# Three PSUM banks for the scan's input products, one for the C times decay product

### Which function is being tuned?

```python
def step(h, inp):
    xt, dtt, bt, ct = inp
    dA = jnp.exp(A[None] * dtt[..., None])
    dB = dtt[..., None] * bt[:, None, :]
    h = dA * h + dB * xt[..., None]
    y = jnp.sum(h * ct[:, None, :], axis=-1)
    return (h, y)
```

### Which lines change?

The four banks that were two for input products (`bbank`) and two for C times decay (`cbank`) become three and one. Input products are made two groups ahead, behind the decay products of the same group. The C products of a group now wait until the copy of the group before has been made.

```diff
-        abank, cbank, bbank = bank[0], bank[1:3], [bank[3], misc]
+        abank, cbank, bbank = bank[0], bank[1], [bank[3], misc, bank[2]]
...
-        B_ORDER = [("B", 0, 0)] + [item for n in range(STEPS)
-                                   for item in ([("B", n + 1, 0)] if n + 1 < NG else []) + after_input(n)]
+        B_AHEAD = 2
+        B_ORDER = [("B", n, 0) for n in range(B_AHEAD)] + [
+            item for n in range(STEPS) for item in ([("B", n + B_AHEAD, 0)] if n + B_AHEAD < NG else []) + after_input(n)]
...
-        b_bank = [k % 2 if k <= b_at["B", NG - 1, 0] else 0 for k in range(len(B_ORDER))]
+        b_bank = [k % 3 if k <= b_at["B", NG - 1, 0] else 0 for k in range(len(B_ORDER))]
...
-                A(caslot(n_), cbank[n_ % 2][:, :], ACT.Copy).then_inc(ca_copied, 1)
+                A(caslot(n_), cbank[:, :], ACT.Copy).then_inc(ca_copied, 1)
...
-                wait(pe, ca_copied, n_ - 1)
+                wait(pe, ca_copied, n_)
...
-                    c_last = mm(cbank[n_ % 2][:, half], ac_table[LOW, cols], split_marks[:, 0, pairs_of(c)], start=True, stop=True)
+                    c_last = mm(cbank[:, half], ac_table[LOW, cols], split_marks[:, 0, pairs_of(c)], start=True, stop=True)
...
-                        expand_b(0, 0)
+                        for k in range(B_AHEAD):
+                            expand_b(0, k)
...
-                    if n_ + 1 < NG:
-                        expand_b(*divmod(n_ + 1, PG))
                     if n_ + 2 < NG:
                         expand_ac(*divmod(n_ + 2, PG))
+                    if n_ + B_AHEAD < NG:
+                        expand_b(*divmod(n_ + B_AHEAD, PG))
```

### What did one profiled run look like?

One profiled execution on the slowest core, in us unless ns is written; L12 is line 12 of the kernel. 1 busy time (PEld: TensorE's weight loads), 2 busy tenths in 40 slices (PEclk: granted clock), 3 DMA queues, 4 the chain that ended last, 5 costly groups with the idle time before them and its releaser, 6 DMA issues.

```text
span 917.6 us, 17820 instructions
## 1 busy us (share of the span) xinstructions
PE 702.3 (77%) x5348; PEld 453.6 (49%) x5349; DVE 589.1 (64%) x1148; ACT 472.0 (51%) x791; POOL 498.2 (54%) x426
## 2 busy tenths in 40 slices
PE   3143668785876768676785778799999999999992
PEld 1011123231322324123241556688888888888882
DVE  5998789878697886978879273665543333333330
ACT  3243346645546554565634827367755555555550
POOL 3377678855978879688796406342222333222222
PEclk9995569686877868778777898989999999999997
DMA  6999801201121121211201223355533333332222
GB/s 209 279 269 272 216 12 33 60 12 47 41 68 50 36 68 56 64 43 34 65 24 43 66 70 79 86 149 141 152 61 48 48 49 52 48 51 47 47 23 23
DMA packets 63984, 74.30 MB, mean 81 GB/s; under 512 B 5895, under 2 KB 57646, under 8 KB 63664
## 3 DMA queue, kind: packets, MB, share of 16 engines
q1 hardware_dynamic: 51632, 57.90, 22.8%
q0 software_dynamic: 12288, 15.58, 10.2%
HBM read 31.44 MB, written 43.52 MB: 82 GB/s over the span
## 4 chain that ended last, share of the span: by engine, by line
PE 59%; DVE 21%; ACT 8%; issue 8%; DMA 1%; SPq 1%; POOL 0%; POOLq 0%; ACTq 0%; DVEq 0%
PE bank L1792 6%; PE ybank L1711 6%; PE bank L1794 6%; PE bank L1793 6%; DVE weights L1224 5%; PE pre L1724 4%; PE pre L1817 3%; PE pre L1818 3%; PE pre L1816 3%; PE ybank L1816 3%; PE ybank L1817 3%; PE ybank L1818 3%; PE bank L1653 2%; ACT arena L866 2%; PE bank L1692 2%
## 5 line engine op out<-in xcount | busy, mean ns | idle before, releaser
L764 POOL DMA_INDIRECT out<-arena x64 | 102.8, 1606 | 227.5 <-DVE arena L1523 205.7
L742 POOL TENSOR_TENSOR weights<-weights,arena 128x512 f32<-128x512 f32 x128 | 181.9, 1422 | 44.3 <-DVE weights L1230 28.7
L1792 PE MATMUL bank<-arena,weights 128*128 128x256 f16 x512 | 142.4, 278 | 15.4 <-issue 7.3
L937 ACT ACTIVATE arena<-bank 128x512 f32<-128x512 f32 x128 | 76.4, 597 | 133.5 <-PE bank L1794 129.2
L1504 DVE SCALAR_TENSOR_TENSOR arena<-arena 128x512 f16<-128x512 f32 x128 | 87.5, 691 | 85.7 <-ACT arena L941 85.5
L1793 PE MATMUL bank<-arena,weights 128*128 128x256 f16 x512 | 141.9, 277 | 0.0
L1794 PE MATMUL bank<-arena,weights 128*128 128x256 f16 x512 | 141.5, 276 | 0.0
L866 ACT ACTIVATE arena<-bank 128x504 f32<-128x504 f32 x100 | 59.3, 593 | 106.4 <-PE bank L1653 103.5
L1224 DVE TENSOR_TENSOR_SCAN weights<-arena,bank 128x512 f32<-128x512 f32 x58 | 70.2, 1210 | 57.2 <-issue 32.5
L1653 PE MATMUL bank<-arena 64*128 64x256 f16 x256 | 59.9, 322 | 54.6 <-ACT arena L866 15.7
L718 POOL TENSOR_TENSOR weights<-weights,arena 128x504 f32<-128x504 f32 x55 | 71.7, 1304 | 53.1 <-DVE weights L1224 51.3
(11 more groups left out here) (284 smaller groups left out, 1595.9 us busy)
## 6 DMA issues: line engine op xcount, KB each, us to landing
dispatch_rows<-weights SPq DMA_DIRECT2D x18, 1192.5 KB, 18.2
arena<-in_w SPq DMA_DIRECT2D x64, 256.0 KB, 4.0
arena<-dispatch_rows SPq DMA_DIRECT2D x33, 265.0 KB, 2.9
out<-rows SPq DMA_DIRECT2D x8, 512.0 KB, 3.2
weights<-in_a_log SPq DMA_DIRECT2D x1, 2048.0 KB, 11.2
weights<-level_scratch SPq DMA_DIRECT2D x1, 1024.0 KB, 5.9
out<-arena POOLq DMA_INDIRECT x64, 3.8
weights<-in_w_inT SPq DMA_DIRECT2D x2, 256.0 KB, 3.1
```

The costliest lines, as they stand in the source:

```text
L742: g.tensor_tensor(pair, pair, c_sb[c % 2].unsqueeze(1).to_broadcast([P, 2, PAIRS]), ALU.mult).then_inc(odd_p, 1)
L764: g.indirect_dma_start(out=out, out_offset=bass.IndirectOffsetOnAxis(tok_i[s][:, k:k + 1], 0), in_=y_sb[s][:, k, :], in_offset=None, compu ...
L1792: mm(o, wh, x_T[s][:, 0, c, :], start=(c == 0), stop=False)
```

### How fast was the old version?

| | |
|---|---|
| median of 3 runs | 920.02 us (919.93 to 921.04) |
| profiled execution | 919.34 us |
| its span | 917.6 us |
| TensorE, VectorE, ScalarE, GpSimd busy, whole span | 702.3, 589.1, 472.0, 498.2 us |
| the same from 100 to 500 us | 294.6, 332.4, 212.7, 314.0 us |
| TensorE busy from 620 to 917 us | 280.4 us of 297 |

### What did the forecast say?

No engine is full in the scan stage; TensorE's in-order service, with input products only one group ahead, was taken to cost the time. 920 - 19 (stalls won) + 4 (single C bank) = 905 us, range 889 to 924.

### What happened to the run time?

The edit cost 1.3% of the run time.

The change made the kernel slower: 932.6 us (931.69 to 935.04, 4 runs) against 920.53 us, a ratio of 1.0133 (95% interval 1.0104 to 1.0162). 905 us was forecast, with a range of 889 to 924. The profiled execution's span is 930.1 us where it was 917.6, 12.5 us more.

A forecast was written before the change was run, and what follows sets the result against it.

The forecast's parts named there:

- what the lead is for: Scan stage, 100 to 500 us: 21 VectorE stalls, 57.2 us, the most to win; two groups ahead wins a third, 19 us.
- The reason given for no more than a third: Scan stage: the next decay product still waits behind TensorE's burst of output projections, so 19 of 57.2 us are won.
- the term for the single bank: Scans: next decay and C products wait for ScalarE's copy, 1.4 us later at one place; 4 us taken in all.
- the lead absorbs such waits: Scans: making input products two groups ahead mostly absorbs the 1.4 us later start, leaving 4 us of cost.
- the serial loop of product, exponential, copy and product: Scans: it paces them; 1.4 us on 14 groups, only 10 us of stalls won, 930 us; slower had chance 0.24.
- The tail: Behind the scans: bound by TensorE, it only starts earlier; no term of its own in the sum.
- the rival that the copy's order is simply the better one: From a follow-up's forecast: copying right behind the exponential is faster by itself, 895 to 905 us; no chance given.

### Why was the prediction wrong?

**The main cause.** The kernel became 12 us slower since taking C times decay down to one PSUM bank costs 24 us with ScalarE's program as it is, and the longer lead of the input products wins back only about half of it. With the single C bank alone, input products as before, the kernel took 944.1 us against 920.3. With ScalarE's copy of that bank moved right behind the exponential, and the whole change otherwise kept, it took 909.0 us instead of 932.6.

**Right: what the lead is for.** The prediction said that VectorE stood idle 57.2 us ahead of scans whose input products came late, behind bursts of other work on TensorE, and that one more group of lead would win about a third, 19 us. In the changed kernel's trace VectorE waits only 3.9 us for an input product ahead of a scan. In runs that differ by the third bank, the lead and the place in TensorE's order that goes with it, the time fell from 944.1 to 932.6 us, and, with the copy moved, from 928.55 to 909.0 us, 19.6 us. That this comes so near to 19 is partly luck: the third was a guess, the win is 11.5 us with the copy where it was, and the two kernels of the second pair also differ in TensorE's mean granted clock in the later chunks (0.71 and 0.78). The reason given for no more than a third, that the next decay product still waits behind the burst, is the smaller part: VectorE now waits 7.5 us for decays, but 21.4 us for projections and 19.9 us for state sums at the gate.

**Wrong: the term for the single bank.** The prediction took one place in the middle of the scans, where TensorE's next products would start 1.4 us later, behind the copy instead of the exponential, said that the lead mostly absorbs this, and put the bank's whole cost at 4 us. It measured 24 us. The 1.4 us were read rightly: at that place the changed kernel's products waited 1.62 us, and in the chunks after the first TensorE waited 47 times for the copy, about 1 us each. The step that failed is that the lead absorbs such waits: with the single bank alone the chunks after the first took 12.7 us longer (375.43 to 388.17 us in one profiled execution each). A wait at TensorE's next product held up what stands behind it in its queue, the state sums among it, and not that product alone. The other 11.6 us were lost in the first chunk, where the waits are longer, up to 6.2 us in the changed kernel. With the copy right behind the exponential the bank's cost is about 3 us (925.1 to 928.55 us); that this is near the 4 us that were taken is chance.

**Missed: the first chunk.** The prediction read a window that starts at 100 us, where the first scan starts at 46.57 us, and a place in a middle chunk. It named the serial loop of product, exponential, copy and product as the risk, at 930 us, near the measured time, but did not see where the loop is longest. In the first chunk ScalarE has a step of the table building between exponential and copy, for which it waits up to 7.24 us on VectorE. The single bank makes TensorE wait behind that copy; TensorE's state sums stand behind its products; the scans have only four buffers in this chunk and wait for the sums; and VectorE's next part of the table stands behind the scan. So each round of a loop over three engines is waited out: three groups lose 4.7 to 4.9 us each, and the first chunk takes 91.35 us from its first scan to its last, where it took 75.86. With a second C bank in the first chunk alone, all else as changed, it took 78.56 us and the kernel 919.85 us. That is the shown cause of 12.8 of these 15.5 us; the other 2.7 us come with the third bank and the earlier input products. TensorE's clock does not account for it: with the copy moved and the bank single the first chunk took 78.25 us at a mean granted clock of 0.93, with the second bank 78.56 at 0.54.

The Trainium skill, "PSUM — Partial Sum Buffer", section "Engine vs sequencer instructions", has ScalarE's and VectorE's queues as strictly first in, first out, and matmuls as starting in program order. The changed kernel's trace agrees: at 70.14 us the copy follows its table step, which had waited 6.26 us, and the sums follow the products that waited 5.98 us for the copy.

**The other things named.** The tail only moved with the last scan, as forecast: the last scan came 13.9 us later, the end 12.5. Of the rival that the copy's order is simply the better one, nothing is left: in the kernel before it makes 925.1 us out of 920.0.

**Open.** Why the moved copy loses 5 us in the kernel before, all of it in the later chunks, isn't shown. VectorE's stalls ahead of the scans are 65.2 us there (49.6 and 15.6) instead of 57.2, and TensorE's granted clock during the projections was 0.83 in chunks in which the kernel before had 1.00 or 0.99. In the later chunks the clock differs between all these runs (means of 0.71 to 0.79), so what they give for the bank and the lead there, 12.7 us included, may hold a part that is the clock's. With the single bank alone the projections had 0.99 to 1.00 and its chunks 2 to 6 (the first is 0) still took 58.0 us and more each, where the kernel before took 55.4 to 56.8 at that clock; so a part of the 12.7 us, at least, is not the clock of the projections.

### What carries over to other kernels?

A PSUM bank taken from one product to double-buffer another was paid for here through the engine that empties it. Before giving one up, read the emptying engine's program between the wait that it shares and the copy, in every stage of the kernel, the first chunk with its set-up work above all, and not at one place in the middle. If the copy stands late in that program, move it up before or with the change: here that turned 12 us of loss into 11 us of gain, though the same move without the change loses 5. And in engines that work in order, a wait in front of a product is a wait in front of all that stands behind it: ask what else, here state sums that free the scan's buffers, will come late, and don't count on the lead of that one product to absorb it. A loss that sits in the set-up part of a kernel doesn't show in a window that starts behind it.

### What did the runs show that was not expected?

- Two edits that each lose by themselves win together with a third, which was not run without the single C bank: one C bank (944.1 us), the copy behind the exponential (925.1), both (928.55), and both with three input banks and two groups of lead 909.0, 1.1% under the kernel before (ratio 0.9886, 0.9835 to 0.9936).
- A stall that is taken away from one instruction of an in-order engine can come back at the next: of VectorE's 57.2 us of stalls for input products 3.9 are left, but 41.3 us (21.4 and 19.9) stand ahead of two other lines which had 0.1 us or less of idle time ahead of them before. Over the chunks after the first VectorE's idle times add up to 57.1 us instead of 59.2; only with the copy moved as well are they down to 43.3.
- The same work in the chunks after the first kept TensorE busy for 280.4 us in the kernel before, at a mean granted clock of 0.79, and for 307.9 us with the single bank and the copy moved, at 0.71.
